# The residual of a scan layer added by TensorE through a diagonal matrix, with ScalarE copying the sum out

### What does this kernel compute?

```python
def _layernorm(x, axis=-1, eps=1e-05):
    m = jnp.mean(x, axis=axis, keepdims=True)
    v = jnp.var(x, axis=axis, keepdims=True)
    return (x - m) / jnp.sqrt(v + eps)

# _forward(x, ...), called with x = _layernorm(L0_attn_x)
h0 = jnp.zeros((B, D_INNER, D_STATE), xs.dtype)
_, ys = jax.lax.scan(step, h0, (...))          # h = Ad_t * h + Bx_t ; y = sum_n h * C_t
y = jnp.transpose(ys, (1, 0, 2))
y = y * jax.nn.silu(res)
out = y @ W_out
return residual + out                           # residual is the normalised x

x = x + _layernorm(_L0_attn_ref(_layernorm(x), ...))
x = x + _layernorm(_L0_ffn_ref(_layernorm(x), ...))
```

### Which lines change?

TensorE's output product no longer closes its accumulation with the last of four matmuls; a fifth multiplies a 128x128 diagonal matrix, which holds `r1` of 128 tokens, with the loaded x. ScalarE writes the diagonals (four per tile, two buffers, slots 8 and 15) and copies each finished half of the bank to `z` (slots 15 and 22). VectorE's four sums per tile are dropped. The wait for the load of x moves to TensorE, and those for the store of x1 and for `hid` move to ScalarE.

```diff
--- before.py
+++ after.py
@@ -56,7 +56,7 @@
 
 
 POST = dict(
-    load=-13, pe_out=(10, 11, 12, 13, 16, 17, 19, 20), dve_z=(15, 22), stats=(24, 42), pow=(27, 45), z2=30, x1=32,
+    load=-13, act_diag=(8, 15), pe_out=(10, 11, 12, 13, 16, 17, 19, 20), act_z=(15, 22), stats=(24, 42), pow=(27, 45), z2=30, x1=32,
     store_x1=35, hid=57, store_hid=59, pe_ht=(60, 63), act_ht=(62, 65), pe_w1=(66, 67), raw=70, silu=84, pe_w2=87,
     act_lg=89, store_lg=90)
 HEAD_AT = 30
@@ -251,6 +251,7 @@
         rs2 = sb("rs2", [P, SUB])
         nm2 = sb("nm2", [P, SUB])
         late = sb("late", [P, DC * T])
+        diag = sb("diag", [P, 2, P])
 
 
         hid = late[:, 0:SUB * DM].rearrange("p (s d) -> p s d", s=SUB)
@@ -278,7 +279,7 @@
         s_res, s_rese = sem("residual_product"), sem("residual_copied")
         d_bcs, d_crep, d_brep, s_brep = (sem("bc_stored"), sem("c_loaded"), sem("b_loaded"),
                                          [sem(f"b_spread_{n}") for n in range(len(SPREADS))])
-        s_abs, s_sp, s_o1, s_ln, s_s, s_o2 = (sem("softplus_abs"), sem("softplus_exp"), sem("softplus_head"),
+        s_abs, s_sp, s_diag, s_ln, s_s, s_o2 = (sem("softplus_abs"), sem("softplus_exp"), sem("diagonal_ready"),
                                               sem("softplus_ln"), sem("softplus_sum"), sem("softplus_rest"))
         s_dt, s_u = sem("dt_ready"), sem("u_ready")
         d_rep = [sem(f"rep_loaded_{c}") for c in range(DC)]
@@ -547,7 +548,14 @@
                             for n in range(2 * (step % 4), 2 * (step % 4) + 2):
                                 s, k = 2 * half + n // DC, n % DC
                                 mm = pe.matmul(po[:, (s % 2) * DM:(s % 2 + 1) * DM], gate[:, par, k, s * P:(s + 1) * P],
-                                               w_out[:, k, :], start=(k == 0), stop=(k == DC - 1))
+                                               w_out[:, k, :], start=(k == 0), stop=False)
+                                if k == DC - 1:
+                                    if n == DC - 1:
+                                        pe.wait_ge(s_diag, 2 * j + half + 1)
+                                        if half == 0:
+                                            pe.wait_ge(d_xo, 16 * (j + 1))
+                                    mm = pe.matmul(po[:, (s % 2) * DM:(s % 2 + 1) * DM], diag[:, s % 2, :], xo[:, s, :],
+                                                   start=False, stop=True)
                             if step % 4 == 3:
                                 mm.then_inc(s_wo, 1)
                     for k, at in enumerate(POST["pe_ht"]):
@@ -728,6 +736,19 @@
                             act.activation(po[:], du[:, c, 1, :], ACT.Identity, bias=1.0).then_inc(s_s, 1)
 
                 def post(t, j, par, second):
+                    for half in range(2):
+                        if t == POST["act_z"][half]:
+                            act.wait_ge(s_wo, 2 * j + half + 1)
+                            if half == 0:
+                                atleast(act, d_x1, 32 * j)
+                                atleast(act, s_hid, j)
+                            act.copy(z[:, 2 * half:2 * half + 2, :].rearrange("p s d -> p (s d)"), po[:]).then_inc(s_z, 1)
+                        if t == POST["act_diag"][half]:
+                            act.wait_ge(s_r1, j + 1)
+                            atleast(act, s_wo, 2 * j + half)
+                            for s in (2 * half, 2 * half + 1):
+                                ins = act.activation(diag[:, s % 2, :], ident[:], ACT.Identity, scale=r1[:, par, s:s + 1])
+                            ins.then_inc(s_diag, 1)
                     for n in range(2):
                         if t == POST["stats"][n] + 2:
                             act.wait_ge(s_dp, 6 * j + 3 * n + 2)
@@ -879,19 +900,6 @@
                             ins = v.bn_aggr(mv2[:, s, :], st2[:, s, :])
                         ins.then_inc(s_dp, 1)
                 def post(t, j, par):
-                    for half, at in enumerate(POST["dve_z"]):
-                        if t == at:
-                            v.wait_ge(s_wo, 2 * j + half + 1)
-                            if half == 0:
-                                v.wait_ge(d_xo, 16 * (j + 1))
-                                v.wait_ge(s_r1, j + 1)
-                                atleast(v, d_x1, 32 * j)
-                                atleast(v, s_hid, j)
-                            for s in (2 * half, 2 * half + 1):
-                                ins = v.scalar_tensor_tensor(out=z[:, s, :], in0=xo[:, s, :], scalar=r1[:, par, s:s + 1],
-                                                             in1=po[:, (s % 2) * DM:(s % 2 + 1) * DM], op0=ALU.mult,
-                                                             op1=ALU.add)
-                            ins.then_inc(s_z, 1)
                     for k in range(2):
                         if t == POST["stats"][0] + k:
                             if k == 0:
```

### What did one profiled run look like?

The page is one execution under the profiler, slowest core; times in us unless marked ns, Lnnn a source line. Parts: engine busy times, 40 slices in busy tenths (PEclk is TensorE's granted clock), DMA queues, the critical chain, the costliest instruction groups (busy, mean ns, idle before and its releaser), DMA issues. The chain is left out here.

```text
span 2251.0 us, 22592 instructions
## 1 busy us (share of the span) xinstructions
PE 1604.7 (71%) x5460; PEld 623.2 (28%) x5460; DVE 1908.4 (85%) x2206; ACT 1361.7 (60%) x2468; POOL 1860.7 (83%) x618
## 2 busy tenths in 40 slices
PE   6676868787786868686868686868778684442690
PEld 2222323223231323132313132322223231101690
DVE  2169999999999999999999999999999999997212
ACT  2357675767576767676767667675767675542121
POOL 0059898989898989999998989898989898980455
PEclk9877888989797979797979898988979795656795
DMA  2093534445444435344535253444544444317642
GB/s 88 20 265 85 129 88 109 118 104 123 104 95 115 111 92 117 101 106 103 123 82 139 71 137 89 119 107 103 123 103 101 115 97 110 88 46 261 218 124 61
DMA packets 143822, 252.66 MB, mean 112 GB/s; under 512 B 26048, under 2 KB 86210, under 8 KB 143712
## 3 DMA queue, kind: packets, MB, share of 16 engines
q1 hardware_dynamic: 138080, 241.18, 42.7%
q0 software_dynamic: 5632, 10.41, 2.0%
HBM read 77.82 MB, written 39.52 MB: 52 GB/s over the span
## 5 line engine op out<-in xcount | busy, mean ns | idle before, releaser
L930 DVE TENSOR_TENSOR_SCAN room<-pa,carry,room 128x512 f32<-128x512 f32 x1024 | 1254.3, 1274 | 82.9 <-POOL room L1099 38.9
L1106 POOL TENSOR_TENSOR room<-room 128x2048 f32<-128x2048 f32 x256 | 1157.8, 4535 | 79.2 <-ACT carry L775 79.2
L782 ACT ACTIVATE pa<-room,neg_a 128x512 f32<-128x512 f32 x1024 | 699.9, 690 | 510.2 <-DVE room L930 505.0
L469 PE MATMUL py<-room,blk 128*32 128x512 f32 x2048 | 338.6, 735 | 322.1 <-POOL room L1106 264.4
L1099 POOL TENSOR_TENSOR room<-room,b_rep 128x2048 f32<-128x2048 f32 x96 | 434.7, 4528 | 46.5 <-DVE room L930 40.7
L916 DVE TENSOR_TENSOR room<-room,pb 128x2048 f32<-128x2048 f32 x160 | 363.0, 2269 | 11.1 <-PE pb L535 11.1
L496 PE MATMUL pp<-xsp,w_conv 128*128 128x512 f32 x512 | 263.7, 647 | 11.6 <-ACT xsp L680 11.6
L526 PE MATMUL pp<-xs,w_dtx 128*128 128x512 f32 x512 | 247.9, 624 | 32.1 <-DVE du L859 31.3
L488 PE MATMUL pp<-xnt,w_in 128*128 128x512 f32 x256 | 163.2, 771 | 82.7 <-ACT xs L687 66.8
L469 PEld LDWEIGHTS py<-room,blk 128*32 128x32 f32 x2048 | 44.5, 117 | 525.5 <-POOL room L1106 349.8
L526 PEld LDWEIGHTS pp<-xs,w_dtx 128*128 128x128 f32 x512 | 95.0, 196 | 183.8 <-issue 118.0
(11 more groups left out here) (169 smaller groups left out, 1768.7 us busy)
## 6 DMA issues: line engine op xcount, KB each, us to landing
room<-du SPq DMA_DIRECT2D x1024, 128.0 KB, 2.4
room<-in_L_ffn_w_dram SPq DMA_DIRECT2D x39, 512.0 KB, 7.7
room<-bc_scratch SPq DMA_DIRECT2D x64, 256.0 KB, 4.9
combine_scratch<-zeros SPq DMA_DIRECT2D x16, 520.0 KB, 7.3
xt<-in_L_attn_x_dram SPq DMA_DIRECT2D x16, 512.0 KB, 3.5
b_rep<-bc_scratch SPq DMA_DIRECT2D x64, 128.0 KB, 3.5
xo<-in_L_attn_x_dram SPq DMA_DIRECT2D x16, 512.0 KB, 5.7
out_dram<-z SPq DMA_DIRECT2D x16, 512.0 KB, 3.1
```

The source lines that it names most:

```text
L469: mm = pe.matmul(py[32 * j:32 * j + 32, :], blk[:], h[:, quad % 4, j, :], start=(g == 0), stop=(g == 3), tile_position=(0, 32 * j))
L782: act.activation(pa[:, decay_bank(t), :], rep[:, c % 2, t % 4, 0, :], ACT.Exp, scale=neg_a[:, a_column(t):a_column(t) + 1]).then_inc(s_exp, 1)
L930: v.tensor_tensor_scan(h[:, quad % 4, t % 4, :], pa[:, decay_bank(t), :], bq[:, quad % 2, t % 4, :], carry[:, par, t:t + 1], ALU.mult, ALU ...
L1106: pool.tensor_tensor(h[:, quad % 4], h[:, quad % 4], c_rep[:, par, quad % 4, :].unsqueeze(1).broadcast_to((P, 4, T)), ALU.mult).then_inc(s ...
```

### How long did it take before?

| | before |
|---|---|
| time, median of 3 runs | 2246.61 us (2245.8 to 2256.07) |
| time of the profiled execution | 2252.76 us |
| its span | 2251.0 us |
| mean granted TensorE clock | 0.84 |
| busy VectorE (DVE) | 1908.4 us, 85% |
| busy GpSimd (POOL) | 1860.7 us, 83% |
| busy TensorE (PE) | 1604.7 us, 71% |
| busy ScalarE (ACT) | 1361.7 us, 60% |
| from 300 to 1900 us: DVE, POOL, PE, ACT busy | 1531.72, 1489.76, 1211.59, 1102.21 of 1600 us |
| output product L549, matmul of 128x256 | 512 matmuls, mean 392 ns; weight load 193 ns |

### What was expected?

VectorE and GpSimd were taken to pace the loop in turn. From 2246.6 us for the kernel before, the likely term of 6 us was taken off, giving 2241 us, range 2229 to 2256.

### Did it help?

Run time stayed within half a per cent, down by 0.23%.

| | before | changed |
|---|---|---|
| median of 20 runs each | 2251.5 us (2244.09 to 2258.26) | 2246.18 us (2241.29 to 2250.38) |
| ratio, 95% interval | | 0.9977 (0.9967 to 0.9986) |
| profiled execution, its span | 2252.76, 2251.0 us | 2242.59, 2240.9 us |
| busy DVE, POOL, PE, ACT of the whole span | 1908.4, 1860.7, 1604.7, 1361.7 us | 1885.9, 1860.5, 1622.4, 1388.8 us |

The changed kernel is faster by 0.23% (0.14 to 0.33%), about 5 us. In 20 runs the kernel before has a median 4.9 us above that of its first three. The two profiled executions lie 10.1 us apart by their spans: the first scan starts 2.6 us earlier in the changed one (137.6 and 135.0 us), first to last scan take 8.4 us less, and the rest 0.8 us more. The start lies between 129.6 and 143.1 us in the eight traces of this study, so one pair of traces says where time went, and only the medians say how much.

What follows compares the result with a forecast made beforehand.

Steps and rivals of the forecast that it cites:

- The mechanism: Whole loop: VectorE and GpSimd pace it in turn, so little of the 24.6 us taken off VectorE arrives.
- The first pair (slot 15): Two sums before a 0.55 us wait for GpSimd's product of inputs: time won on VectorE only lengthens that wait.
- The second pair (slot 22): With these two sums gone the following scan can start at 1119.72 instead of 1120.08 us, about 0.4 us gained.
- the limit named: After slot 22: the following scan needs ScalarE's exp, running from 1119.03 us for 0.69 us, just behind a SiLU.
- The gap of 0.92 us in GpSimd's chain: After slot 22 GpSimd's next wait for the scan caps the gain at 0.92 us per tile, about 13 us.
- Prices of the added work: ScalarE: two copies of 0.579 us and four short scaled copies per tile; TensorE: four matmuls and weight loads, about 2 us.
- the bound of 3.5: ScalarE's added copies and short scaled copies together take at most 3.5 us per tile.
- Covered: Slot 15: ScalarE's added work is covered by the removed pair and the 0.55 us wait.
- the forecast of about a microsecond: End of the kernel: the last two tiles' tail may grow by about a microsecond.
- The level that the sum started from: Time of the kernel before, 2246.61 us, from which the likely gain of 6 us was taken.

### Why was the prediction right or wrong?

The main cause: VectorE lost 1.54 us of work per tile, 24.6 us in all, and 5 us arrived (ratio 0.9977, 0.9967 to 0.9986), because other engines end the waits right behind the places where that work stood. With the sums left out and nothing put in their place the kernel was still only 10 us faster (0.9955, 0.9938 to 0.9971). With GpSimd and ScalarE relieved by work left out (most of one GpSimd product and the three SiLUs per tile), the same change was worth 19.0 us, 2224.07 to 2205.08 us.

- **The mechanism: most of the removed work is lost to GpSimd's and ScalarE's chains.** Right. Scan 15 to scan 24 took 16.06 us per tile before and 15.57 after, 0.49 less where 1.54 us of work was taken out.
- **The first pair (slot 15): nothing arrives, as the wait for GpSimd at slot 20 gets longer.** Nearly right in its sum (8.79 and 8.75 us for scans 15 to 21), half right in its way. Most of the 0.77 us went into a wait that the prediction doesn't have, 0.52 us per tile at slot 16 for ScalarE's exp, which comes out of a SiLU there. The wait for GpSimd at slot 20 grew from 0.82 to 0.97 us. (The profile books 0.19 of the 0.97 to an exp that this scan doesn't need; the scan starts 0.12 us after GpSimd's product in eleven of twelve tiles.) GpSimd stood right behind ScalarE: in the changed kernel without the SiLUs the wait at slot 16 was gone, the one at slot 20 was 1.46 us, and scans 15 to 21 still took 8.63 us. That the first pair brings exactly nothing isn't shown: with the change for the first half alone scan 15 to scan 24 took 15.87 us, 0.19 less than before, and the kernel 2250.42 us (ratio 0.9994, 0.9979 to 1.0008).
- **The second pair (slot 22): about 0.4 us arrives.** Near in size, 0.45 us, and 0.31 us (scan 15 to scan 24) with the second half alone changed. That it is so near is in part luck, as the limit named, the exp of the next scan, was only the first of two. In six of twelve tiles the next scan does start 0.03 us after that exp. But behind that scan VectorE's maximum of the softplus waits for the exp of |x| (L723), which ScalarE reaches after table load, SiLU of the gate, SiLU of the router, table load, two exps and |x|: from 1105.12 to 1112.60 us, 7.48 us. In the changed kernel the maximum starts 0.03 us after it in all twelve tiles, in the kernel before in six. In the tile read before, the same row of work ran from 1113.99 to 1121.48, 7.49 us, and the scan ahead of the maximum ended at 1121.36 and the maximum started at 1121.51: it waited already. Without the SiLUs scans 21 to 24 took 6.30 us in place of 6.82.
- **The gap of 0.92 us in GpSimd's chain as the upper bound, 13 us in all.** It held: GpSimd's waits for the scans fell from 35.3 to 29.2 us in 300 to 1900 us, and with the sums wholly left out to 27.1, 8.2 us less.
- **Prices of the added work.** 0.574 us for a copy, 0.39 for a diagonal and 0.379 for a matmul: 2 x 0.574 + 4 x 0.39 = 2.7 us per tile for ScalarE, under the bound of 3.5. "Covered" was nearly right; leaving out the sums without any added work was some 0.2% better than the change, with intervals that just overlap. For TensorE the prediction counted four matmuls per tile, about 2 us. The trace holds two records for each of these float32 matmuls, 104 in 13 tiles, of 0.379 us, and they keep it busy for 30.9 us, 2.4 us per tile, with 1.5 us of weight loads beside them; no scan was seen to wait for them. The tail after the last scan grew by 0.8 us (234.7 to 235.5), but it lies between 233.0 and 240.1 us in the eight traces, so the forecast of about a microsecond is neither borne out nor refuted.
- **The level that the sum started from: the step that failed.** I took off 6 us from 2246.61 us, the median of three runs that spread from 2245.8 to 2256.07, and wrote 2241. In 20 runs the kernel before has 2251.5 us. As a difference the sum was good, 5.6 us against 5.3; as a time it was 5 us low (2246.18), and seen from the better known level it stands for a gain of 10.5 us, twice the measured one. With a forecast of 0.25% and a spread of 0.5% among three runs, the level was the largest uncertainty, and the prediction has no term for it. That the difference came out so well is luck in part too: the slots of the one pair of traces differ by 0.61 us per tile, 0.19 of it in slots 0 to 12 where nothing was changed, and the medians by 0.33.

The Trainium skill's "Perfetto Trace Analysis", section "Identifying the Most-Contended Engine", takes the engine with the highest occupancy as the one to improve first. VectorE has it here, 85% against 83% for GpSimd, and lightening it by 24.6 us brought 5: occupancy chose the engine, not the place. The next section of the page, "Optimization Strategy", on finding what ends the gaps in a stretch, is what the slots agree with.

The Trainium skill's "ScalarE: Activation LUTs", section "What ACT_TABLE_LOAD costs", puts a switch at 1283 ns of load and about 1380 ns of drain. The load agrees (1.28 us); no drain is seen: the load began at 1105.12 us, just after the copy that ended at 1105.10, and the SiLU followed at 1106.41. In all 80 loads of the changed trace from 300 to 1900 us the load starts 0.02 us after the work before it, and the next work 1.29 to 1.30 us after the load's start.

### What carries over to other kernels?

Where two engines are each over 90% busy in a loop, follow every removed stretch to the next wait of its engine and ask what ended that wait, and what would have ended it next; the second one is not in the row. Check the name in the row against the kernel, as an instruction that merely ended last can be named: here an exp for two slots later. In this kernel 0.77 us saved ahead of a wait for a gapless engine shortened the stretch up to that wait's end by 0.04 us, and what was saved behind it could bring no more than that engine's next gap, 0.92 us. Before a forecast of a few tenths of a per cent, look at the spread of the times that it starts from.

### What did the runs show of the hardware?

The recorded duration of a scan isn't its cost. It had a mean of 1275 ns in the trace before, 1266 in the changed kernel and 1263 in the relieved changed kernel, yet the scans started equally far apart: four in a row took 4.81 us before, (4.81 - 1.275) / 3 = 1.18 us each, and eight in the relieved changed kernel 9.50 us, (9.50 - 1.263) / 7 = 1.18. So a shorter mean duration of the scans is no time won. Why the records differ by some 10 ns is left open.
